# Four placements on TensorE in a fused graph network: eigenvalue counts and points, 132-column shares, transposes behind the scores, halved LSTM matmuls

**Profile.** How to read it: one execution, slowest core, us unless ns; L and a number is a source line. 1 busy time by engine, 2 the same in 40 slices (tenths; PEclk the granted TensorE clock), 3 DMA queues, 4 the chain that set the end, 5 groups by cost and what they waited for, 6 DMA issues and landing times. The chain is left out here.

```text
span 522.6 us, 8561 instructions; the slowest of 8 cores (514.2 to 522.6 us)
## 1 busy us (share of the span) xinstructions
PE 484.2 (93%) x2231; PEld 357.0 (68%) x2233; DVE 416.2 (80%) x2951; ACT 183.2 (35%) x403; POOL 178.0 (34%) x257
## 2 busy tenths in 40 slices
PE   4598999999999979999989989999999969998995
PEld 3357878888899868788666564444887748776573
DVE  3576898889788766787789899799999847674995
ACT  1325444132422222321364331121114727563345
POOL 2406634142433332323443160000000547800994
PEclk9799999999999989999989989999999979798998
DMA  7997200000000000000000000000000002500002
GB/s 165 308 330 238 82 1 2 1 2 1 2 1 1 2 1 1 1 2 1 1 2 0 3 0 1 1 1 1 1 1 2 0 1 39 83 1 0 1 2 80
DMA packets 12528, 17.75 MB, mean 34 GB/s; under 512 B 3008, under 2 KB 9664, under 8 KB 12480
## 3 DMA queue, kind: packets, MB, share of 16 engines
q1 hardware_dynamic: 9072, 14.58, 9.1%
q0 software_dynamic: 1664, 1.57, 1.9%
q10 hardware_dynamic: 1744, 1.07, 0.9%
HBM read 14.59 MB, written 1.05 MB: 30 GB/s over the span
## 5 line engine op out<-in xcount | busy, mean ns | idle before, releaser
L560 PE MATMUL ps<-arena,lstm_weights 128*128 128x256 f32 (+2 forms) x768 | 160.9, 362 | 3.6 <-POOL arena L435 3.5
L560 PEld LDWEIGHTS ps<-arena,lstm_weights 128*128 128x128 f32 x768 | 131.4, 194 | 17.9 <-POOL arena L435 4.0
L918 ACT ACTIVATE arena<-ps,w_bias 128x256 f32<-128x256 f32 (+2 forms) x126 | 46.5, 446 | 104.3 <-PE ps L560 103.0
L560 PE MATMUL ps<-arena,w 128*128 128x512 f32 x128 | 55.6, 594 | 0.0
L1152 DVE TENSOR_SCALAR ps<-ps 128x1 int32<-128x1 int32 x62 | 10.3, 166 | 49.1 <-PE ps L508 48.8
L560 PEld LDWEIGHTS ps<-arena,w 128*128 128x128 f32 x128 | 24.1, 190 | 29.9 <-issue 29.9
L843 ACT ACTIVATE arena<-ps 128x1024 f32<-128x1024 f32 x18 | 18.4, 1020 | 65.6 <-PE ps L560 65.6
L424 POOL TENSOR_TENSOR arena<-arena 128x256 f32<-128x256 f32 (+2 forms) x18 | 11.6, 643 | 86.2 <-ACT arena L918 86.0
L1315 DVE RECIPROCAL rc<-pivot 128x24 f32<-128x24 f32 x124 | 37.6, 303 | 0.0
L1642 POOL TENSOR_TENSOR b_pro_low<-b_srcT,b_at_low 128x512 fp32r<-128x512 f32 x24 | 24.2, 1042 | 30.3 <-DVE b_at_low L2097 29.3
L446 POOL TENSOR_SCALAR neg_mean<-row_sums 128x4 f32<-128x4 f32 x4 | 0.9, 234 | 97.0 <-ACT x L853 97.0
(11 more groups left out here) (462 smaller groups left out, 1091.7 us busy)
## 6 DMA issues: line engine op xcount, KB each, us to landing
lstm_weights<-in_WihT SPq DMA_DIRECT2D x4, 1024.0 KB, 14.0
lstm_weights<-in_WhhT SPq DMA_DIRECT2D x3, 1024.0 KB, 19.4
w<-in_L_W SPq DMA_DIRECT2D x1, 2048.0 KB, 19.4
w<-in_L_W SPq DMA_DIRECT2D x1, 1024.0 KB, 23.1
out<-lstm_weights SPq DMA_DIRECT2D x4, 256.0 KB, 2.2
x<-in_x ACTq DMA_DIRECT2D x2, 256.0 KB, 5.3
x<-in_x SPq DMA_DIRECT2D x2, 256.0 KB, 7.1
w_g<-in_Wg ACTq DMA_DIRECT2D x2, 256.0 KB, 9.0
```

Of the source, the lines that this page charges most:

```text
L560: ins = nc.tensor.matmul(out, lhsT, rhs, **flags)
L918: return a(GATE[:, (LSTM + u) % SLOTS, q, 0:n], gate_ps(LSTM + u, q, n), func, bias=bias[:, b:b + 1])
```

**Timings so far.**

| What | Value |
| --- | --- |
| device time, median of 3 runs (range) | 526.17 us (523.97 to 526.23) |
| the profiled execution: device time | 524.35 us |
| the profiled execution: span of the slowest core | 522.6 us (cores 514.2 to 522.6) |
| TensorE matmul busy | 484.2 us, 93% |
| TensorE weight load busy | 357.0 us, 68% |
| VectorE busy | 416.2 us, 80% |
| ScalarE, GpSimd busy | 183.2 us, 178.0 us |
| mean granted TensorE clock, core 0 | 0.957 |

**Reference program.**

```python
# layer 0: two graph convolutions, then windows of 1 to 4 nodes through an LSTM, h replaced at each window's end
h = relu(einsum('ts,bsh->bth', adj, x @ Wg0 + bg0)); h = relu(einsum('ts,bsh->bth', adj, h @ Wg1 + bg1))
for p in range(1, 5):
    last = lstm_last(Wih[p-1], Whh[p-1], bih[p-1], bhh[p-1], h[:, :nw*p].reshape(-1, p, 256))
    h = h.at[:, arange(nw) * p + p - 1].set(last)
# layer 1: three convolutions with adj * adj (256 -> 512 -> 1024 -> 256)
# layer 2: spectral. U: eigenvectors of the normalised Laplacian of adj
_, U = eigh(L_norm)
out = U @ (relu((U.T @ x) @ W1 + b1) @ W2 + b2)
# layer 3: attention over 512 edges, 4 heads
e = einsum('behd,hd->beh', leaky_relu(Xq[:, src] + Xq[:, dst], 0.2), a) + log(adj[src, dst] + 1e-8)
attn = softmax of e over the edges of each source; Y = segment_sum(attn * Xv[:, dst], src) @ W_out.T
```

**Change tried.**

- The first count is let in after 13800 columns, not 14600; the points 3450 columns after it, not 1800; the next pass 12700 columns later, not 13300.
- `mm` halved a matmul in which a step of the eigenvectors fell due only where its right-hand side had three dimensions and 256 columns. Now it does so for every accumulating matmul of the LSTM, also with two dimensions or with 160 or 176 columns, and nowhere else.
- The matmuls of the shares (hidden units times the weighted queries) have 132 columns, not 4; later ones write over the surplus, and only 4 columns of each are read.
- The transposes of layer 3's input stand behind the last score, not ahead of the last two; ScalarE copies the low scores ahead of the transposes.
- The scaling of the head vectors by 0.8 moves on GpSimd from the start of layer 2 to ahead of layer 1's layernorm.

```diff
-SETUP_COLS = 14600
-POINT_COLS = 1800
-PASS_COLS = (13300, 13300, 13300)
+SETUP_COLS = 13800
+POINT_COLS = 3450
+PASS_COLS = (12700, 13300, 13300)
...
+            chain(g.tensor_scalar(E.APAD[:, :, :], E.APAD[:, :, :], 0.8, None, ALU.mult))
...
-                half = n // 2
-                if len(rhs.shape) == 3 and n == 2 * P and left[0] <= half and not flags["start"]:
-
-                    w = rhs.shape[1] // 2
-                    nc.tensor.matmul(out[:, 0:half], lhsT, rhs[:, 0:w, :], start=False, stop=False)
-                    left[0] = next(eigen, 1 << 30) - half
-                    return nc.tensor.matmul(out[:, half:n], lhsT, rhs[:, w:2 * w, :], **flags)
+                outer = len(rhs.shape) == 3
+                w = rhs.shape[1] // 2
+                part = w * rhs.shape[2] if outer else w
+                if lstm[0] and left[0] <= part and not flags["start"]:
+
+                    low, high = (rhs[:, 0:w, :], rhs[:, w:, :]) if outer else (rhs[:, 0:w], rhs[:, w:])
+                    nc.tensor.matmul(out[:, 0:part], lhsT, low, start=False, stop=False)
+                    left[0] = next(eigen, 1 << 30) - (n - part)
+                    return nc.tensor.matmul(out[:, part:n], lhsT, high, **flags)
...
-            g.tensor_scalar(APAD[:, :, :], APAD[:, :, :], 0.8, None, ALU.mult).then_inc(heads_sb, 1)
...
-                    last = mm(ps[:, 5, t * HEADS:(t + 1) * HEADS], UHT[:, t * P:(t + 1) * P], W2c[:, 0:HEADS],
+                    last = mm(ps[:, 5, t * HEADS:(t + 1) * HEADS + P], UHT[:, t * P:(t + 1) * P], W2c[:, 0:HEADS + P],
...
                 scores(b)
-                if b == GB - 3:
-                    transposed(0, SLOTS[b % len(SLOTS)])
-                if b == GB - 2:
-                    transposed(1, SLOTS[b % len(SLOTS)])
+            for h in range(2):
+                transposed(h, SLOTS[(GB - 3 + h) % len(SLOTS)])
...
+            act.wait_ge(score_ps, GB)
+            a(ESL[:, :], ps[ROWS:2 * ROWS, 4, :], ACT.Copy).then_inc(low_score_sb, 1)
             for h in range(2):
                 act.wait_ge(xv_ps, h + 1)
                 bank = SLOTS[(GB - 3 + h) % len(SLOTS)]
                 a(XRT[:, :, h * HN:(h + 1) * HN], ps[:, bank:bank + 2, :], ACT.Copy).then_inc(xv_sb, 1)
-            act.wait_ge(score_ps, GB)
-            a(ESL[:, :], ps[ROWS:2 * ROWS, 4, :], ACT.Copy).then_inc(low_score_sb, 1)
```

More of the change, by code:

```diff
@@ L545, in _ @@
             eigen = eigen_matmuls()
-            left = [1 << 30]
+            left, lstm = [1 << 30], [False]
             def mm(out, lhsT, rhs, **flags):
@@ L647, in _ @@
             pe.wait_ge(S.emptied, H2 + 2)
+            lstm[0] = True
             for u in range(0, NU, 2):
@@ L677, in _ @@
                             .then_inc(S.filled, 1)
+            lstm[0] = False
             for h in range(2):
@@ L1665, in _ @@
                                 b2s[:, k:k + 1, :].to_broadcast([P, HALF, D]), ALU.add).then_inc(biased_sb, 1)
-            g.tensor_scalar(APAD[:, :, :], APAD[:, :, :], 0.8, None, ALU.mult).then_inc(heads_sb, 1)
             g.memset(AQ[:, :, :, :], 0.0).then_inc(heads_sb, 1)
+            g.tensor_copy(AHL[:, :, :], APAD[:, :, :]).then_inc(heads_sb, 1)
             pool.wait_ge(heads_sb, 2)
-            g.tensor_copy(AHL[:, :, :], APAD[:, :, :]).then_inc(heads_sb, 1)
-            pool.wait_ge(heads_sb, 3)
             high, low = slice(ROWS - HEADS, ROWS), slice(2 * ROWS - HEADS, 2 * ROWS)
@@ L1802, in scores @@
                 if b == 0:
-                    pe.wait_ge(heads_sb, 4)
+                    pe.wait_ge(heads_sb, 3)
                 col0 = ROWS - HEADS - HEADS * b
```

**After the run.** Change in run time: -2.4%.

The changed kernel took 513.26 us (median of 4 runs), the kernel before 525.62 us in the runs beside it. The ratio is 0.9762, with a 95% interval of 0.9725 to 0.9798.

The account below looks back on a forecast made before the run. TensorE (93% busy) bounds the kernel, VectorE's eigenvalue chain nearly as long. Terms of 4, 2 and 1.4 us sum to 7.4 us, perhaps 1 us more from the clock, offset by the slowest core: likeliest 518.5 us, between 511.5 and 524.0.

Parts of the forecast that it names:

- Shares: Sixteen 4-column records ahead of the scores: the lower clock there loses 3.3 us; at 132 columns given 60%, counted 2 us.
- Transposes: Two transpose groups leave the path ahead of the last score for TensorE's 2.0 us exponential wait: 1.4 of 1.8 us.
- lump of 1 us: Some of the lower clock following the removed waits may go as well: about 1 us, beside the 7.4 us sum.
- Points: TensorE's 2.6 us wait for the points goes whole, with points 1650 columns later and counts 800 earlier.
- Halving: More halved LSTM matmuls end reflections some 2000 columns earlier; the 2.1 us last-eigenvector wait goes; with Points, 4 us.
- Scaling: Moving the 0.8 scaling on GpSimd brings nothing, since the heads are ready 8 us before they are used.
- The other side: Denser reflections come before VectorE finishes; TensorE stands 0.1 us at some 50, clock falls, 530 us; slower by over 0.5%: 0.05.

**Why the prediction was right in direction and too small.**

The prediction said 518.5 us, 511.5 to 524.0 us, faster with 0.82. Measured: 513.26 us. That lies within the range, near its lower end: 12.4 us were gained, and not the some 7.5 us of the forecast. The range held although nearly every term was too small. Part of that is luck: a new wait of 3.9 us, behind the reflections, stands against the gain, and the slowest core gained 1 us less than the median core (13.4 us).

**Main cause.** The change takes away short waits of TensorE and one run of very narrow matmuls, and with each goes a stretch at 1.2 GHz behind it. The mean granted clock of the dies rose from 0.960 and 0.957 to 0.979 and 0.983. On the median core the time in which TensorE's matmuls ran fell by 8.4 us with no matmul taken out, and the time in which none ran by 4.7 us. By the undo runs and the medians of eight cores, the gain is made of the shares (4.4 us), the transposes (3.1 us) and the placement of the eigenvalue work (5.7 us with halving and places undone together). That is 13.2 us, where the slowest core gained 12.4 us and the median core 13.4 us. Putting the scaling back as well costs 2.8 us, and these are not a fourth part of the gain: they lie in two stretches that were slow before anyway. With the eigenvalue work undone the first stretch of layer 2 took 13.2 us with the scaling moved, and in the kernel before 13.3 us with it not moved.

**Shares: right cause, too small a size.** The prediction gave 3.3 us of lost speed a chance of 60% and counted 2 us. With the shares alone back at 4 columns, the stretch from the first edge sums to the share scores grew by 4.4 us on the median core (0.50 granted for 8 us on core 3, all eight cores 2.9 to 6.0 us). Two things made the term small. A chance of 60% on a yes or no gives a mean and not what happens in either case. And the 3.3 us were read on core 0, one of three cores on which this stretch took 30.8 us before; on the other five it took 32.4 us. The cause itself was shown: a granted clock of 0.50 to 0.66 behind the 4-column shares on every core of the kernel before, and 1.00 with 132 columns.

**Transposes: the move was priced, the clock behind the wait was not.** The prediction counted 1.4 of 1.8 us, since the value products start later. With the transposes alone put back the scores took 1.8 us more, the way to the exponential 0.2 us less, and the rest 1.5 us more. So the 0.4 us held back for the value products were about 0.2 us, and the missing 1.5 us are the clock after the 2.0 us wait for the exponential. It had been put in a lump of 1 us for all removed waits.

**Points: either part takes the wait away, and its size was too small.** The prediction took the 2.6 us wait off whole and credited the new places. With the three constants alone put back the wait did not return, and the kernel was as fast as with the change (ratio 0.9762 for both). With the old halving alone put back it did not return either; only with both put back it did, at 2.75 us. The wait existed because two VectorE instructions took 4.24 us beside GpSimd's and 1.94 us without. Its price was mis-sized too: behind it the granted clock was 0.59 to 0.80 over 8 us, and the same records that took 13.7 us around the wait took 8.4 us without it. In the changed kernel the placement makes a new wait of 1.8 us at the next count. The pass there was cut from 13300 to 12700 columns (with 13300 the wait is 0.8 us), and GpSimd slows one VectorE instruction in it by 2.2 us. Where the old halving is kept, the new places do help: layer 2 at 415.7 us instead of 419.6 us.

**Halving: right on the last eigenvectors, with a wait that was not foreseen.** The prediction had the reflections end some 2000 columns earlier and the 2.1 us wait for the last eigenvectors go. The median core's reflections end at 257.7 us instead of 261.0 us; by the columns between, 14 fp32 records of 128 columns (7 matmuls) and 3 bf16 records of 512 columns, it is about 2400. The wait for the last eigenvectors is 0.2 to 0.5 us. With it went the half-speed products at the start of layer 2 (3.75 to 1.95 us), more than the 1 us lump allowed for. With the halving alone put back the median core's span grew by 2.6 us. But TensorE, through with the reflections sooner, now stands 3.9 us for `x` from GpSimd right behind them, in every run with the wider halving (at most 0.8 us without it), and the clock is 0.57 to 0.79 over the next 8 us. The prediction has no term for this. Points and halving together were put at 4 us; put back together they cost 5.7 us.

**Scaling: wrong.** The prediction said it brings nothing, since the head vectors are ready 8 us before their use. That looked at who uses the result, not at what stands behind the instruction on GpSimd. With the scaling alone put back the inverse root came later, the queries waited 1.1 us for it, TensorE 1.4 us for them, and the shares behind ran at half speed: 2.8 us by the stretches, 3.8 us by the median cores' spans over four executions. In the kernel before, a slow start of layer 2 hid this; it became a term once the clock was up.

**The other side.** Reflections that come before VectorE is ready would have shown as TensorE waiting for the matrix at many of 62 places. Such waits did grow, but little: on the median core from 0.9 to 1.4 us in all, in 2 to 4 places (0.6 to 2.5 us over the cores before, 1.2 to 2.6 us after), and not 0.1 us at each of some 50.

**What stays open.** Of the runs with one part put back, the times of the slowest core tell only the one with halving and places both undone clearly from the change; the other ratio intervals overlap with its own. The median cores' spans tell all of them apart but the one with the old places, so what the places are worth beside the wider halving stays open (the kernel without them was 0.7 us faster on the mean, with a scatter of 3.6 us). How the gain splits over the waits of layers 0 and 1 rests on one execution each. Why a wait brings the clock down on one core and not on another is not shown.

**What to carry to other kernels.**

Price a wait of TensorE with the stretch behind it, not by its own length: here waits of 1.4 to 2.8 us were followed by products at half speed on most cores, and one wait of 2.6 us cost some 5.4 us. Look for matmuls of a few columns in a row, since the profile counts them as busy; at equal time a wide one kept the clock up. Before an instruction is called free because its result is early, look at what stands behind it on its engine. Compare the median of the cores and not only the slowest one, when the slowest is a different core each time.

**What the hardware did that I had not expected.**

Sixteen 4-column records count as a fully busy TensorE and still bring the clock down: 8 us at 0.50 behind them, against 1.00 behind sixteen of 132 columns that take about as long (2.07 us). Behind a wait of 1.4 us for the queries the 132-column records took up to 3.73 us instead of 2.07 us, on seven of eight cores. But a wait does not always bring the clock down: behind the new one of 1.8 us at the next count it stayed at 1.00 over 8 us on six of the eight cores and was 0.79 on two. The Trainium skill, "TensorE: Matmul & The Clock Gate", section "HAM oscillation — how this bites in real kernels", describes how a wait of TensorE, there one for DMA of some 3 to 5 us, re-throttles the array so that the work behind it starts slowly. The traces agree, with 3.64 us instead of 1.95 us behind the waits of the tail, and shorter waits were enough here: those of the tail are 2.1, 0.4 and 0.9 us.

A VectorE tensor_tensor of two SBUF inputs and 768 elements a partition took 2.12 us on average while GpSimd ran tensor operations, and 0.97 us without (4.24 and 1.94 us for two). The Trainium skill, "SBUF — State Buffer", section "Who interferes with whom", says that a VectorE instruction with two SBUF inputs contends with a GpSimd instruction that reads SBUF. The traces agree. In the changed kernel the collision did not vanish but moved: an instruction of only 24 elements, beside GpSimd's product, took 2.36 us where the next one of the same kind took 0.17 us (VectorE's timeline, core 3).

```profile
294.42 2.36 DVE L1313 TENSOR_TENSOR pivot<-D_end,lam 128x24 f32<-128x24 f32 x1
296.70 0.17 DVE L1315 TENSOR_TENSOR shifted<-D_end,lam 128x24 f32<-128x24 f32 x1
```
